# One merged semaphore wait ahead of three VectorE operations of an LSTM recurrence

**Trace summary.** The page is one execution under the profiler, slowest core; times in us unless marked ns, Lnnn a source line. Parts: engine busy times, 40 slices in busy tenths (PEclk is TensorE's granted clock), DMA queues, the critical chain, the costliest instruction groups (busy, mean ns, idle before and its releaser), DMA issues. The chain is left out here.

```text
span 8886.8 us, 624664 instructions
## 1 busy us (share of the span) xinstructions
PE 7041.0 (79%) x278357; PEld 5474.4 (62%) x278365; DVE 4208.4 (47%) x21242; ACT 2138.4 (24%) x11947; POOL 280.8 (3%) x295
## 2 busy tenths in 40 slices
PE   7888888888888888888888888888888888576777
PEld 4666666666666666666666666666666666453455
DVE  5444444444444444444444444444444444566812
ACT  1222222222222222222222222222222222222322
POOL 0000000000000000000000000000000000112411
PEclk9999999999999999999999999999999999788788
DMA  3000000000000000000000000000000000000233
GB/s 130 2 2 2 2 2 2 2 2 2 2 2 2 2 2 2 2 2 2 2 2 2 2 2 2 2 2 2 2 2 2 2 2 2 25 6 17 75 135 112
DMA packets 99290, 127.30 MB, mean 14 GB/s; under 512 B 30880, under 2 KB 83512, under 8 KB 98360
## 3 DMA queue, kind: packets, MB, share of 16 engines
q1 hardware_dynamic: 96184, 118.49, 4.1%
q0 software_dynamic: 3072, 8.39, 0.3%
HBM read 91.14 MB, written 35.65 MB: 14 GB/s over the span
## 5 line engine op out<-in xcount | busy, mean ns | idle before, releaser
L393 PE MATMUL scan_sums_if<-rec_wh,scan_hT 128*4 128x128 f32 x32752 | 1457.5, 273 | 0.0
L520 DVE STREAM_TRANSPOSE scan_sums_if<-scan_sums_if 128x128 f32<-128x128 f32 x2048 | 679.1, 332 | 1200.1 <-PE scan_sums_if L393 1200.1
L393 PE MATMUL scan_sums_o<-rec_wh,scan_hT 128*4 128x64 f32 x32752 | 1133.8, 219 | 0.0
L393 PE MATMUL scan_sums_if<-rec_wi,scan_hT 128*4 128x128 f32 x16384 | 635.0, 273 | 502.5 <-DVE scan_hT L527 502.5
L464 ACT ACTIVATE scan_tanh_if<-scan_sums_if 128x16 f32<-128x16 f32 x2048 | 377.3, 184 | 2543.5 <-DVE scan_sums_if L520 2543.5
L393 PE MATMUL scan_sums_g<-rec_wh,scan_hT 128*4 128x64 f32 x32752 | 946.5, 219 | 0.0
L393 PE MATMUL scan_sums_if<-rec_wa,scan_aT 128*4 128x128 f32 x16384 | 635.5, 273 | 273.4 <-ACT scan_aT L477 273.4
L402 PE MATMUL scan_scores<-rec_kp,scan_hT 128*4 128x64 f32 x16384 | 416.3, 219 | 510.0 <-DVE scan_hT L527 510.0
L393 PEld LDWEIGHTS scan_sums_if<-rec_wi,scan_hT 128*4 128x4 f32 x16384 | 331.9, 85 | 696.2 <-DVE scan_hT L527 691.5
L393 PEld LDWEIGHTS scan_sums_g<-rec_wh,scan_hT 128*4 128x4 f32 x32752 | 719.1, 87 | 9.0
L393 PEld LDWEIGHTS scan_sums_if<-rec_wh,scan_hT 128*4 128x4 f32 x32752 | 719.0, 87 | 4.5
(11 more groups left out here) (292 smaller groups left out, 12301.2 us busy)
## 6 DMA issues: line engine op xcount, KB each, us to landing
scan_gx<-gx_scratch SPq DMA_DIRECT2D x4096, 4.0 KB
experts_bias<-in_b SPq DMA_DIRECT2D x40, 640.0 KB, 3.8
gx_scratch<-gx_out SPq DMA_DIRECT2D x32, 512.0 KB, 2.9
moe_w<-in_w SPq DMA_DIRECT2D x16, 1024.0 KB, 12.5
slots_x<-route_zero SPq DMA_DIRECT2D x40, 128.0 KB, 1.7
experts_x<-slots_x SPq DMA_DIRECT2D x40, 128.0 KB, 2.0
slots_y<-experts_y SPq DMA_DIRECT2D x40, 128.0 KB, 1.7
gx_x<-in_x_steps SPq DMA_DIRECT2D x32, 128.0 KB, 2.6
```

Of the source, the lines that this page charges most:

```text
L393: last = nc.tensor.matmul(sums[layer][g][32 * j:32 * j + B, 0:WIDTH[g]], state[:, k, 0:B], weight[:, k, j, COLUMNS[g]], start=start and k ...
L520: nc.vector.transpose(turned[l][g], sums[l][g][:, 0:WIDTH[g]]).then_inc(gates_turned[l][g], 1)
```

**Starting point.**

| What | Value |
|---|---|
| time, median of three runs | 8883.31 us (8883.11 to 8890.32) |
| the profiled execution's own time, and its span | 8888.59 us, 8886.8 us |
| busy: PE, DVE, ACT | 7041.0, 4208.4, 2138.4 us |
| mean granted TensorE clock | 0.972 |
| PE idle before the first product with `hT` of layer 0, ended by `hT` of L527 | 502.5 us in all |
| PE idle before the first product of the scores, ended by `hT` of L527 | 510.0 us in all |
| PE idle before the first product with `pT` | 122.0 us in all |
| TENSOR_REDUCE of L530 in two steps in a row starts at | 4000.24 and 4007.58 us |

**Reference program.**

```python
h0, c0 = _lstm_cell(xin, h0, c0, Wi0, Wh0, bi0, bh0)
h1, c1 = _lstm_cell(h0, h1, c1, Wi1, Wh1, bi1, bh1)
q = h1 @ Wq.T
attn = jax.nn.softmax(jnp.einsum('bh,bsh->bs', q, context), axis=-1)
mixed = jnp.einsum('bs,bsh->bh', attn, context)
a2 = jnp.tanh(jnp.concatenate([mixed, h1], axis=-1) @ Wo.T + bo)
# in _lstm_cell:
c2 = jax.nn.sigmoid(f) * c + jax.nn.sigmoid(i) * jnp.tanh(gg)
h2 = jax.nn.sigmoid(o) * jnp.tanh(c2)
```

**Change tried.** Where one VectorE operation waited for two semaphores at the step's number, both events now add to one semaphore, and the operation waits for it once, at twice the step's number. `c_terms` counts the factors of the cell (VectorE) and the tanh of the cell gate (ScalarE), `h_factors` counts the tanh of the output gate and of the cell (both ScalarE), and `p_turned` counts the two transposes of the softmax (both VectorE). No operation on data is added, removed or moved.

```diff
@@ -357,13 +357,12 @@
         neg_max, inv = m.sbuf("neg_max", [P, 1]), m.sbuf("inv", [P, 1])
         gates_summed = [[m.sem(f"summed_{g}{l}") for g in ("if", "g", "o")] for l in range(2)]
         gates_turned = [[m.sem(f"turned_{g}{l}") for g in ("if", "g", "o")] for l in range(2)]
-        if_tanh, g_tanh, o_tanh, c_tanh, c_terms = ([m.sem(f"{n}{l}") for l in range(2)]
-                                                    for n in ("if_tanh", "g_tanh", "o_tanh", "c_tanh", "c_terms"))
+        if_tanh, c_terms, h_factors = ([m.sem(f"{n}{l}") for l in range(2)] for n in ("if_tanh", "c_terms", "h_factors"))
         c_done = [m.sem(f"c_done{l}") for l in range(2)]
         h_ready = [m.sem(f"h_ready{l}") for l in range(2)]
         a_ready = m.sem("a_ready")
-        (scores_done, max_done, exps_done, exps_turned, inv_turned, probs_ready, a_summed, inv_done, a_turned, a_kept, zeroed) = (
-            m.sem(n) for n in ("scores_done", "max_done", "exps_done", "exps_turned", "inv_turned", "probs_ready", "a_summed",
+        (scores_done, max_done, exps_done, p_turned, probs_ready, a_summed, inv_done, a_turned, a_kept, zeroed) = (
+            m.sem(n) for n in ("scores_done", "max_done", "exps_done", "p_turned", "probs_ready", "a_summed",
                                "inv_done", "a_turned", "a_kept", "zeroed"))
         gx_loaded = [m.sem(f"gx_loaded{i}") for i in range(2)]
         gx_added = m.sem("gx_added")
@@ -463,11 +462,11 @@
                         act.wait_ge(gates_turned[l][IF], n)
                         nc.scalar.activation(tanh_if[l][:], gatesT[l][IF], ACT.Tanh).then_inc(if_tanh[l], 1)
                         act.wait_ge(gates_turned[l][G], n)
-                        nc.scalar.activation(of_terms(added[l], 0), gatesT[l][G][:, 0], ACT.Tanh).then_inc(g_tanh[l], 1)
+                        nc.scalar.activation(of_terms(added[l], 0), gatesT[l][G][:, 0], ACT.Tanh).then_inc(c_terms[l], 1)
                         act.wait_ge(gates_turned[l][O], n)
-                        nc.scalar.activation(tanh_o[l][:], gatesT[l][O][:, 0], ACT.Tanh).then_inc(o_tanh[l], 1)
+                        nc.scalar.activation(tanh_o[l][:], gatesT[l][O][:, 0], ACT.Tanh).then_inc(h_factors[l], 1)
                         act.wait_ge(c_done[l], n)
-                        nc.scalar.activation(tanh_c[l], of_terms(cell[l], 2), ACT.Tanh).then_inc(c_tanh[l], 1)
+                        nc.scalar.activation(tanh_c[l], of_terms(cell[l], 2), ACT.Tanh).then_inc(h_factors[l], 1)
                     act.wait_ge(max_done, n)
                     nc.scalar.activation(exps[:], scores[:, 0:S + 1], ACT.Exp, bias=neg_max[:],
                                          accum_out=total).then_inc(exps_done, 1)
@@ -519,11 +518,9 @@
                             dve.wait_ge(gates_summed[l][g], n)
                             nc.vector.transpose(turned[l][g], sums[l][g][:, 0:WIDTH[g]]).then_inc(gates_turned[l][g], 1)
 
-                        dve.wait_ge(c_terms[l], n)
-                        dve.wait_ge(g_tanh[l], n)
+                        dve.wait_ge(c_terms[l], 2 * n)
                         nc.vector.tensor_tensor_scan(cell[l], factors[l], added[l], 0.0, ALU.mult, ALU.add).then_inc(c_done[l], 1)
-                        dve.wait_ge(o_tanh[l], n)
-                        dve.wait_ge(c_tanh[l], n)
+                        dve.wait_ge(h_factors[l], 2 * n)
                         nc.vector.scalar_tensor_tensor(hT[l][:].rearrange("p k b -> p (k b)"), tanh_o[l][:].rearrange("p k b -> p (k b)"),
                                                        1.0, tanh_c[l], ALU.add, ALU.mult).then_inc(h_ready[l], 1)
                     dve.wait_ge(scores_done, n)
@@ -531,11 +528,10 @@
                     dve.wait_ge(exps_done, n)
                     nc.vector.reciprocal(inv[:], total).then_inc(inv_done, 1)
 
-                    nc.vector.transpose(expsT[:].rearrange("p k s -> p (k s)"), exps[:, 0:S]).then_inc(exps_turned, 1)
+                    nc.vector.transpose(expsT[:].rearrange("p k s -> p (k s)"), exps[:, 0:S]).then_inc(p_turned, 1)
                     dve.wait_ge(inv_done, n)
-                    nc.vector.transpose(invT[:], inv[:].broadcast_to([P, 32])).then_inc(inv_turned, 1)
-                    dve.wait_ge(exps_turned, n)
-                    dve.wait_ge(inv_turned, n)
+                    nc.vector.transpose(invT[:], inv[:].broadcast_to([P, 32])).then_inc(p_turned, 1)
+                    dve.wait_ge(p_turned, 2 * n)
                     nc.vector.tensor_tensor(pT[:], expsT[:, :, 0:B], invT[:, None, 0:B].broadcast_to([P, 2, B]),
                                             ALU.mult).then_inc(probs_ready, 1)
                     dve.wait_ge(a_summed, n)
```

**Outcome.** New time over old: 0.9744, so faster.

The changed kernel takes 8653.94 us (median of four runs, 8652.78 to 8667.22) against 8883.21 us for the kernel before (four runs as well, 8881.65 to 8890.32): a ratio of 0.9744, with a 95% interval of 0.9727 to 0.9761, or 229 us less. The profiled execution took 8667.22 us, with a span of 8665.4 us and the same mean granted clock, 0.972.

What follows compares the result with a forecast made beforehand. The prediction took latency to bound the kernel: 0.12 us at `hT` plus 0.03 us at `pT` make 0.15 us a step, times 1,024 about 154 us, so 8883 - 154 = 8729, stated as 8730 us, range 8640 to 8830 us.

Steps and rivals of the forecast that it cites:

- A step is one chain of latencies, so a delay ahead of `hT` is paid in full.: Whole step of 7.34 us: one chain through TensorE, VectorE and ScalarE; delay at `hT` paid 1,024 times for each layer.
- The second wait ahead of `hT` costs 0.06 us in each layer, 0.12 us a step.: VectorE operation making `hT`: starts 0.10 us after its tanh, against 0.04 us with one wait; two layers give 0.12 us.
- The second wait ahead of the probabilities costs 0.03 us.: VectorE operation making `pT`, 0.10 us after the transpose before it: should gain 0.03 to 0.06 us a step, 0.03 taken.
- The scan before `hT` gains nothing, since VectorE itself holds it.: Scan of the cell on VectorE: probably held by VectorE, so nothing counted for its two waits; at most 0.03 us each.
- Slower, if two engines that add to one semaphore pass the event on later.: At both scans, a shared semaphore adds 0.03 us with no gain elsewhere: 61 us, 8945 us; chance of slower 0.04.
- Only the probabilities gain, 8850 us.: Likelier miss: the 0.10 us ahead of `hT` belongs to any wait for the cell's tanh; only `pT` gains, about 8850 us.

**Why the prediction was right, and where it was mis-sized.**

The main cause: of two waits ahead of one VectorE operation, the one written last becomes an instruction of its own in the sequencer, and in two of the three places, ahead of `hT` and of the probabilities `pT`, it held the event that comes last, so that the operation started 0.10 us after that event instead of 0.03. Both places lie on the chain of every step. With only the order of those waits turned round, and not one taken away, the kernel took 8679.6 us against 8884.7 us: 205 of the 229 us that the change gained. The merge works because no separate wait is left to hold the late event; the trace of the changed kernel has none in these places.

- *A step is one chain of latencies, so a delay ahead of `hT` is paid in full.* Right. With the two semaphores of `hT` merged and nothing else changed, VectorE's idle time before `hT` fell by 143.3 us, TensorE's before its two products with `hT` by 138.0 us together, and the time by 137 us.
- *The second wait ahead of `hT` costs 0.06 us in each layer, 0.12 us a step.* Nearly right in size: 0.07 us by the idle times, and 137 us with that pair merged alone, where 123 us were forecast. The comparison that gave it was a good one: the same kind of operation with one wait started 0.04 us after a tanh of ScalarE, with two 0.10 us; as means of the whole trace it is 32 and 102 ns. That the cost belongs to a second wait as such was wrong, as the order alone shows.
- *The second wait ahead of the probabilities costs 0.03 us.* This is the term that was mis-sized. The low end of the 0.03 to 0.06 us read from the same gap of 0.10 us was taken, without a row that spoke for it. With that pair merged alone the gap fell by 70 ns and the time by 74 us, where 31 us were forecast.
- *The scan before `hT` gains nothing, since VectorE itself holds it.* Nearly right. With that pair merged alone its start did not move, but its record became 8 ns shorter (184 to 176 ns), and the time fell by 11 us. So the waits did not hold its start, as forecast, but they did hold its end: with a separate wait the scan ended 280 ns behind the start of that wait, which here, though it held the earlier event, was 8 ns too late. With the two waits turned round the separate wait came 57 ns later, the scan ended 58 ns later, and the kernel took 120 us more.
- *Slower, if two engines that add to one semaphore pass the event on later.* Not seen: the only pair that two engines share is that of the scan, and merged alone it was 11 us faster. *Only the probabilities gain, 8850 us.* Not seen either: with one wait for both events the gap ahead of `hT` fell from 0.10 to 0.03 us, and that was the larger part.

So 154 us were forecast and 229 us came: 14 us more at `hT`, 43 us more at the probabilities, 11 us at the scan, and 7 us that the three merges gave only together. Most of these 7 us can be put down to the scan, whose record was 3.9 us longer in all with the pair of `hT` merged alone and 1.8 us longer with that of the probabilities; all of them are within what executions of one program differ by.

What the prediction did not see is that it is not the number of waits that costs, but when the separate one comes. It took the price of a second wait as fixed; the trace had the separate waits with their times and shows which event each of them held. The Trainium skill, in "Perfetto Trace Analysis", section "Identifying Dependency Chains", says that an instruction that waits on several engines may have EventSemaphore instructions put in front of it for the further conditions. This trace agrees at the scan, whose two events come from VectorE and ScalarE: 2,048 of them stand before it. It has 2,048 before `hT` as well, where both events come from ScalarE, and 1,024 before the probabilities, where both come from VectorE itself; so here two semaphores were enough.

The Trainium skill, in "VectorE: DVE Perf Modes", section "Rules for kernel authors", advises for chained operations to reduce their number and not that of the semaphores. Here the operations are the same in number, and one semaphore less to wait for ahead of `hT` gave 137 us; for an operation that waits for two events on a chain of latencies the measurement decides otherwise.

**What to carry to other kernels.**

Where an operation on a chain of short steps needs two events, look in the trace for the separate wait ahead of it and at which of the events it ends. If it is the later one, either write the waits so that the operation itself holds the late event, which here gave 205 us without a change of any semaphore, or let both events count on one semaphore. Where the separate wait holds the event that comes before the other (by some 55 ns at the scan), merging is worth little (11 us here), and the wrong order can cost more than merging gives (120 us at the scan). One semaphore for two events is safe only where neither event of the next step can come before both of this step have; here the next step's events need this step's result, or come in order from one engine. All this was measured on VectorE in one kernel.

**What was not expected of the hardware.**

- An operation behind a separate wait for the late event started 0.10 us after that event, and 0.03 us after it when the operation held the event itself; the separate wait's own record is 21 ns, and the operation started 66 ns behind the start of it.
- The scan's record depends on how it was waited for: 184 to 187 ns with the separate wait on the earlier event, 176 to 179 ns with one wait, 216 ns with the separate wait on the later event. In all five kernels with a separate wait there, the scan ended 280 to 281 ns behind the start of the wait, as a mean. About half of the 120 us that the wrong order cost is this longer record; what in the engine takes the 280 ns no run here tells.
- The step of the same program lasted 7.121 us in one profile and 7.107 us in another, at a mean granted clock of 0.972 and 0.971.
